# A decoder layer with routed experts: router product in plain float32, one-hot rows made by whole-tile comparisons, table matmuls two steps later

### What is the reference?

```python
def reference(x, ctx_2048, W_qkv, W_out, b_out, Wq, Wk, Wv, router_weight, gate_proj, up_proj, down_proj):
    # x, ctx_2048: (4, 512, 512) float32
    x = x + attn(layernorm(x))            # 16 heads of 32, window of 128, rotary
    x = x + xattn(layernorm(x), ctx_2048) # 32 heads of 16, rms-normed q and k
    x = x + moe(layernorm(x))
    return x

def moe(x, router_weight, gate_proj, up_proj, down_proj):   # E, I, TOPK = 64, 192, 8; CAP = 256
    logits = xf @ router_weight                              # (2048, 512) @ (512, 64)
    probs = softmax(logits)
    topw, topi = top_k(probs, TOPK)
    topw = topw / topw.sum(axis=-1, keepdims=True)
    flat_e = topi.reshape(-1)
    order = argsort(flat_e)
    se, tok = flat_e[order], order // TOPK
    pos = arange(m * TOPK) - starts[se]
    valid = pos < CAP
    xe = zeros((E, CAP, d)).at[se, pos].set(xf[tok], mode='drop')
    h = silu(einsum('ecd,edi->eci', xe, gate_proj)) * einsum('ecd,edi->eci', xe, up_proj)
    ye = einsum('eci,eid->ecd', h, down_proj)
    contrib = where(valid[:, None], ye[se, min(pos, CAP - 1)], 0.0) * flat_w[order][:, None]
    return zeros((m, d)).at[tok].add(contrib)
```

### What does the change do?

- The router product is four plain float32 matmuls per token tile, on the transposed tile as VectorE copied it (`take_turned`), in place of twelve on high and low parts. The split of the tile (ScalarE, VectorE) and of the router weights goes.
- The one-hot blocks of a tile are made by three instructions over 128x1024 float16 elements, two comparisons of two tensors and one multiplication, in place of 16 instructions over 128x128. The place k is the innermost index, so the table matmuls read their operands with a stride of 8 elements. `column` and `row` become float16, and columns are counted from 1.
- The table matmuls of a tile stand two steps behind its one-hot rows; the last four tiles are laid on two steps.
- The gates of a batch are scaled ahead of that step's one-hot rows, and the loads of the fourth expert's weights are issued with those of the second and third.
- The semaphores at the end of each stage are cleared by five engines, a fifth each.

```diff
@@ -65,8 +65,28 @@
         with self.nc.Block() as block:
             @block.sync
             def _(sp):
-                for s in self.sems:
+                for s in self.sems[0::5]:
                     sp.sem_clear(s)
+
+            @block.tensor
+            def _(pe):
+                for s in self.sems[1::5]:
+                    pe.sem_clear(s)
+
+            @block.vector
+            def _(dve):
+                for s in self.sems[2::5]:
+                    dve.sem_clear(s)
+
+            @block.scalar
+            def _(act):
+                for s in self.sems[3::5]:
+                    act.sem_clear(s)
+
+            @block.gpsimd
+            def _(pool):
+                for s in self.sems[4::5]:
+                    pool.sem_clear(s)
 
 
 def product(pe, out, hi_l, lo_l, hi_r, lo_r, chunks, part=None, stop=True):
@@ -629,15 +649,13 @@
         m = Phase(nc, ctx, "xa")
         wh = m.sb("wh", [P, 3, C, D], F32R)
         wl = m.sb("wl", [P, 3, C, D], F32R)
-        rh = m.sb("rh", [P, C, E], F32R)
-        rl = m.sb("rl", [P, C, E], F32R)
+        rw = m.sb("rw", [P, C, E])
         m.sems += w_w
         kT = m.sb("kT", [P, PAIRS, S], F32R)
         qT = m.sb("qT", [P, PAIRS, S], F32R)
         tri = m.sb("tri", [P, P], BF16)
         ones = m.sb("ones", [P, P], BF16)
-        from0 = m.sb("from0", [P, P], F16)
-        from1 = m.sb("from1", [P, P], F16)
+        from1 = m.sb("from1", [P, P, TOPK], F16)
         first = m.sb("first", [P, E])
         token1 = m.sb("token1", [P, NT])
         sizes = (8 * S, 2 * T * H2 * (D2 + 1), 2 * D, D, H2, H2, H2, H2, 2 * H2, 2 * H2)
...
@@ -723,21 +738,19 @@
                 dve.memset(ones[:], 1.0).then_inc(w_k, 1)
                 dve.wait_ge(w_c, 48)
                 dve.tensor_copy(tri[:], table_c[:, 0]).then_inc(w_k, 1)
-                dve.tensor_copy(from0[:], table_c[:, 1]).then_inc(w_k, 1)
-                dve.tensor_scalar(from1[:], table_c[:, 1], 1.0, None, ALU.add).then_inc(w_k, 1)
-                dve.tensor_scalar(first[:], table_c[:, 1, 0:E], float(CAP), 1.0, ALU.mult, ALU.add).then_inc(w_k, 1)
+                dve.tensor_scalar(from1[:], table_c[:, 1].unsqueeze(2).to_broadcast([P, P, TOPK]), 1.0, None, ALU.add).then_inc(w_k, 1)
+                dve.tensor_scalar(first[:], table_c[:, 1, 0:E], float(CAP), float(P + 1), ALU.mult, ALU.add).then_inc(w_k, 1)
                 dve.tensor_scalar(token1[:], token1[:], 1.0, None, ALU.add).then_inc(w_k, 1)
                 for n in range(3 * C):
                     dve.wait_ge(w_hi, n + 1)
                     dve.tensor_tensor(wl[:, n // C, n % C], banks[n % len(banks)], wh[:, n // C, n % C].bitcast(F32),
                                       ALU.subtract).then_inc(w_lo, 1)
-                dve.wait_ge(w_hi, 3 * C + 1)
-                dve.tensor_tensor(rl[:], rw[:], rh[:].bitcast(F32), ALU.subtract).then_inc(w_lo, 1)
+                dve.wait_ge(w_r, 16)
 
         xs = stage[:, 0:2 * T * D].rearrange("p (i t d) -> p i t d", i=2, t=T)
         hl = stage[:, 2 * T * D:2 * T * D + 2 * C * P].bitcast(F32R).rearrange("p (i c q) -> p i c q", i=2, c=C)
         token_at, row_at = [stage[:, 2 * T * D + 2 * C * P * i:2 * T * D + 2 * C * P * (i + 1)].bitcast(F16)
-                            .rearrange("p (i k q) -> p i k q", i=2, k=TOPK) for i in range(2)]
+                            .rearrange("p (i q k) -> p i q k", i=2, k=TOPK) for i in range(2)]
         st6 = m.sb("st6", [P, 2, T, 6])
         mv = m.sb("mv", [P, 2, T, 2])
         ve = m.sb("ve", [P, 2, T])
...
@@ -765,8 +777,8 @@
         run = m.sb("run", [P, 3, E], BF16)
         picked = m.sb("picked", [P, T, TOPK])
         fold = m.sb("fold", [P, T, TOPK])
-        column = m.sb("column", [P, NT, TOPK])
-        row = m.sb("row", [P, NT, TOPK])
+        column = m.sb("column", [P, NT, TOPK], F16)
+        row = m.sb("row", [P, NT, TOPK], F16)
         table = pr[:, 1, 0:P]
 
 
@@ -810,9 +822,9 @@
             return pos_step(b) + 1
 
         def hot_step(n):
-            return STEPS * (B - 1) + 2 * (n + 1 + n // (2 * T)) if n < NT - T else pos_step(B - 1) + 1
-
-        WALK = range(begin(0, 0) - 2, STEPS * B + 13)
+            return STEPS * (B - 1) + 2 * (n + 1 + n // (2 * T)) if n < NT - T else pos_step(B - 1) + 1 + n % T // 2
+
+        WALK = range(begin(0, 0) - 2, STEPS * B + 14)
         TILES = [(n, j) for n in range(B) for j in range(KQ)]
         ROUTED = [(b, t) for b in range(B) for t in range(T)]
 
...
@@ -969,13 +978,12 @@
                 for r in at(rn_step, w, ROUTED):
                     store_normal(*r)
                 if w == rn_step(B - 1, T - 1):
-                    load_weights(range(1, 3))
+                    load_weights(range(1, weights_of.AHEAD))
                 for b in range(B):
                     if w == gate_step(b):
                         store_gates(b)
                 for n, t in at(lambda n, t: rn_step(n - 2, t), w, [(n, t) for n in range(2, B) for t in range(T)]):
                     load_x(n, t)
-            load_weights(range(3, weights_of.AHEAD))
             for t in range(T):
                 sp.wait_ge(st_x[t], 16 * B)
                 sp.wait_ge(st_n[t], 16 * B)
@@ -1044,16 +1052,9 @@
                 if kind == "x":
                     at_least(act, s_pr, number(b, j) - 1)
                     act.activation(xh[:, j % 2], b0[:], ACT.Copy).then_inc(s_high, 1)
-                elif kind == "kn":
-                    k = number(b, j)
-                    at_least(act, st_h, 32 * k)
+                else:
+                    at_least(act, st_h, 32 * number(b, j))
                     act.activation(hl[:, 0], b0[:], ACT.Copy).then_inc(s_high, 1)
-                else:
-                    k = b * T + j
-                    before = (b, j - 2) if own_bank("route", b) else divmod(k - 1, T)
-                    if before[0] >= 0 and before[1] >= 0:
-                        act.wait_ge(s_b0, USE["logits", *before] + 1)
-                    act.activation(route_split(b, j)[0], route_bank(b, j), ACT.Copy).then_inc(s_high, 1)
 
             def squares(n, j, i):
 
...
@@ -1190,13 +1191,14 @@
             def low(kind, b, j):
 
                 dve.wait_ge(s_high, HIGH[kind, b, j] + 1)
-                if kind == "x":
-                    hi, lo, bank = xh[:, j % 2], xl[:, j % 2], b0[:]
-                elif kind == "kn":
-                    hi, lo, bank = hl[:, 0], hl[:, 1], b0[:]
-                else:
-                    (hi, lo), bank = route_split(b, j), route_bank(b, j)
-                dve.tensor_tensor(lo, bank, hi.bitcast(F32), ALU.subtract).then_inc(s_free, 1)
+                hi, lo = (xh[:, j % 2], xl[:, j % 2]) if kind == "x" else (hl[:, 0], hl[:, 1])
+                dve.tensor_tensor(lo, b0[:], hi.bitcast(F32), ALU.subtract).then_inc(s_free, 1)
+
+            def take_turned(b, t):
+                dve.wait_ge(s_b0, USE["route", b, t] + 1)
+                if t >= 2:
+                    dve.wait_ge(s_b0, USE["logits", b, t - 2] + 1)
+                dve.tensor_copy(turned_x[:, t % 2], route_bank(b, t)).then_inc(s_free, 1)
 
             def take_out(b, g):
                 k = b * G + g
@@ -1245,9 +1247,9 @@
                     last = dve.max(picked[:, t], code[:, t])
                 last.then_inc(s_pick, 1)
                 dve.wait_ge(s_pick, b + 1)
-                dve.tensor_scalar(fold[:], picked[:], 1.0 / P, -(P + 1) / 2 / P, ALU.mult, ALU.add).then_inc(s_fold, 1)
+                dve.tensor_scalar(fold[:], picked[:], 1.0 / P, -(3 * P + 1) / 2 / P, ALU.mult, ALU.add).then_inc(s_fold, 1)
                 dve.wait_ge(s_fold, b + 1)
-                dve.tensor_scalar(column[:, tiles], fold[:], ROUND, ROUND, ALU.add, ALU.subtract).then_inc(s_slot, 1)
+                dve.tensor_scalar(column[:, tiles], fold[:], ROUND, ROUND - 1, ALU.add, ALU.subtract).then_inc(s_slot, 1)
                 dve.wait_ge(s_slot, 2 * b + 1)
                 dve.scalar_tensor_tensor(row[:, tiles], column[:, tiles], -float(P), picked[:], ALU.mult, ALU.add).then_inc(s_slot, 1)
 
@@ -1265,12 +1267,10 @@
                 dve.wait_ge(s_slot, 2 * (n // T + 1))
                 if n >= 2:
                     dve.wait_ge(s_tab, n - 1)
-                for k in range(TOPK):
-                    dve.tensor_scalar(row_at[:, i, k], from1[:], row[:, n, k:k + 1], None, ALU.is_equal)
-                for k in range(TOPK):
-                    last = dve.tensor_scalar(token_at[:, i, k], from0[:], column[:, n, k:k + 1], token1[:, n:n + 1],
-                                             ALU.is_equal, ALU.mult)
-                last.then_inc(s_hot, 1)
+                dve.tensor_tensor(token_at[:, i], from1[:], column[:, n:n + 1].to_broadcast([P, P, TOPK]), ALU.is_equal).then_inc(s_col, 1)
+                dve.tensor_tensor(row_at[:, i], from1[:], row[:, n:n + 1].to_broadcast([P, P, TOPK]), ALU.is_equal)
+                dve.wait_ge(s_col, n + 1)
```

(33 more changed lines are left out.)

### What does the profiler show before the change?

The page is one execution under the profiler, slowest core; times in us unless marked ns, Lnnn a source line. Parts: engine busy times, 40 slices in busy tenths (PEclk is TensorE's granted clock), DMA queues, the critical chain, the costliest instruction groups (busy, mean ns, idle before and its releaser), DMA issues. The chain is left out here.

```text
span 1761.9 us, 28899 instructions
## 1 busy us (share of the span) xinstructions
PE 1443.3 (82%) x9667; PEld 1066.1 (61%) x9667; DVE 1052.7 (60%) x2102; ACT 980.6 (56%) x1982; POOL 771.0 (44%) x494
## 2 busy tenths in 40 slices
PE   3988898989966578988988856672999999999990
PEld 2777776777744444444444323242899999999880
DVE  4667576666636524344444453445888888888880
ACT  3555454545532246755755733431777787777770
POOL 2444343443432024434434400001577777777762
PEclk9999899989987989999999976775999999999995
DMA  8000000000012581691681670033799999999986
GB/s 308 1 25 13 13 25 25 13 13 25 7 36 72 116 147 56 116 188 37 111 180 35 110 123 1 4 128 120 212 300 291 301 301 296 296 299 288 294 169 120
DMA packets 133108, 229.82 MB, mean 130 GB/s; under 512 B 17865, under 2 KB 51145, under 8 KB 132496
## 3 DMA queue, kind: packets, MB, share of 16 engines
q1 hardware_dynamic: 103184, 154.98, 32.3%
q0 software_dynamic: 29248, 72.53, 18.6%
q10 hardware_dynamic: 576, 0.98, 0.2%
HBM read 163.78 MB, written 71.83 MB: 134 GB/s over the span
## 5 line engine op out<-in xcount | busy, mean ns | idle before, releaser
L1038 ACT ACTIVATE shared<-xa_ring 128x1024 f32<-128x1024 f32 x256 | 247.2, 1029 | 142.9 <-PE xa_ring L1420 142.6
L1000 POOL TENSOR_TENSOR shared<-shared,xa_half 128x32 f32<-128x32 f32 x24 | 130.3, 5429 | 244.7 <-DVE shared L1159 244.7
L282 POOL TENSOR_TENSOR sa_prob<-sa_prob,sa_rinv 128x1024 f32<-128x1024 f32 x64 | 121.3, 1896 | 247.5 <-DVE sa_rinv L445 247.5
L1587 POOL DMA_INDIRECT ex_xg<-xn,token x128 | 169.3, 1322 | 86.5 <-issue 56.8
L340 ACT ACTIVATE sa_prob<-sa_sc_ps,sa_nmax 128x256 f32<-128x256 f32 x256 | 118.0, 473 | 113.4 <-DVE sa_nmax L432 113.4
L75 PE MATMUL ex_ba<-ex_xh,ex_wh 128*128 128x256 f32 x512 | 150.8, 295 | 5.8 <-DVE ex_xl L1701 3.7
L1432 PE MATMUL xa_out<-shared 128*17 128x512 f32 x1024 | 148.4, 654 | 0.6 <-ACT shared L1038 0.4
L76 PE MATMUL ex_ba<-ex_xl,ex_wh 128*128 128x256 f32 x512 | 146.1, 285 | 0.0
L77 PE MATMUL ex_ba<-ex_xh,ex_wl 128*128 128x256 f32 x512 | 146.0, 285 | 0.0
L1688 DVE TENSOR_TENSOR ex_wl<-shared,ex_wh 128x1024 fp32r<-128x1024 f32 (+1 forms) x128 | 116.9, 955 | 41.0 <-ACT ex_wh L1631 40.9
L432 DVE TENSOR_REDUCE sa_nmax<-sa_sc_ps 128x2 f32<-128x512 f32 x128 | 83.1, 687 | 67.6 <-PE sa_sc_ps L577 67.6
(11 more groups left out here) (235 smaller groups left out, 4024.4 us busy)
## 6 DMA issues: line engine op xcount, KB each, us to landing
shared<-in_L_ffn_gate_proj_dram SPq DMA_DIRECT2D x64, 384.0 KB
shared<-in_L_ffn_up_proj_dram SPq DMA_DIRECT2D x64, 384.0 KB
turned<-stage SPq DMA_DIRECT2D x64, 256.0 KB, 2.8
shared<-in_L_ffn_down_proj_dram SPq DMA_DIRECT2D x64, 256.0 KB
xa_kT<-turned SPq DMA_DIRECT2D x96, 128.0 KB, 7.3
xa_qT<-turned SPq DMA_DIRECT2D x96, 128.0 KB, 9.0
shared<-in_L_ffn_down_proj_dram SPq DMA_DIRECT2D x64, 128.0 KB
sa_x<-in_x_dram SPq DMA_DIRECT2D x16, 256.0 KB, 2.8
```

Source lines behind the costliest of these rows:

```text
L282: pool.tensor_tensor(prob[:, 4 * g:4 * g + 4, :], prob[:, 4 * g:4 * g + 4, :], rinv[:, 4 * g:4 * g + 4].unsqueeze(2).to_broadcast([P, 4, 2 ...
L1000: pool.tensor_tensor(power[:, i], ms[:, i], half[:], ALU.pow).then_inc(s_pw, 1)
L1038: act.activation(prob[:, w % 2, 2 * i:2 * i + 2, :], ring[i][:], ACT.Exp, scale=D2 ** -0.5).then_inc(s_ex[i], 1)
L1587: pool.indirect_dma_start(out=xg[:, e % RING, j, :], out_offset=None, in_=xn3, in_offset=bass.IndirectOffsetOnAxis(token[:, at:at + 1], 0))\
```

### How long did it take before?

| what | before |
|---|---|
| median of three (lowest to highest) | 1760.61 us (1759.91 to 1761.31) |
| the profiled execution: own time, span | 1763.67 us, 1761.9 us |
| TensorE, VectorE, ScalarE, GpSimd busy | 82%, 60%, 56%, 44% |
| mean granted TensorE clock | 0.914 |
| first one-hot token block of the first tile (L1271) | 1022.3 us |
| exponentials of the last step end | 1165.3 us |
| the last table result (L1281) starts | 1207.64 us |
| experts' first instruction on ScalarE (L1631) | 1216.40 us |

### Did it help?

Faster: a run takes 3.9% less time than it did.

The changed kernel takes 1691.54 us (1689.02 to 1691.87), where the kernel before took 1760.26 us beside it: ratio 0.9609, 95% interval 0.9592 to 0.9626, so 68.7 us less. The span of the profiled execution fell by 72.2 us, from 1761.9 to 1689.7 us.

| stretch | before | after | difference |
|---|---|---|---|
| start to the load of the context (end of self-attention) | 523.4 | 515.6 | -7.8 |
| from there to the store of the third batch's sums | 497.2 | 498.4 | +1.3 |
| last batch: to the store of the fourth batch's sums | 148.6 | 96.8 | -51.8 |
| tail: to the experts' first instruction on ScalarE | 47.2 | 35.9 | -11.3 |
| experts, to the end | 545.5 | 543.0 | -2.6 |

A forecast was written before the change was run, and what follows sets the result against it. It took TensorE's waits for VectorE's blocks in cross-attention's last batch, and a serial tail, as the bound: 40 + 8 + 3 + 4 + 7 - 4 + 2 = 60 us saved, so 1700 us, between 1682 and 1724 us.

The forecast's parts named there:

- The wait: Last batch: nearly all 49.4 us of TensorE waiting for one-hot blocks before twelve tiles' table matmuls goes; 40 us counted as gain.
- the deduction: Last batch: ScalarE's two exponentials set the shortest step, so some saved wait returns as TensorE waiting there; 40 us counted.
- The clock, 8 us: Last batch: the clock fell to 0.50 between waits, 1.00 after them; denser work should keep it up, saving 8 us.
- Strided operands, 4 us back: Table matmuls: reading strided operands may cost back 4 us of the gain.
- The prediction's own way to a slower kernel: Strided operands slow 128 table matmuls by 0.4 us each, dearer router matmuls, clock at half: about 1768 us; slower 0.02.
- Tail, router product, 3 us: Tail: plain router matmuls and the shorter split save perhaps 0.8 us on each of four tiles, 3 us.
- Tail, blocks, 4 us: Tail: three wide instructions take 1.5 to 2.5 us per tile instead of 3.25 us of VectorE; four tiles save 4 us.
- Clearing, 5 us and 2 us: Five engines clearing semaphores save 5 us between the last table result and the experts, 2 us at other stage ends.
- Router products of the earlier batches, 2 us gained: Earlier batches: the changed router products give 2 us.

### Why was the prediction right, and which of its terms were off?

The prediction said 1700 us, in a range from 1682 to 1724 us, by a sum of 60 us. The change made the kernel 68.7 us faster, 1691.5 us. Below, the last batch is the stretch from the store of the third batch's sums to that of the fourth, in which the table matmuls of twelve tiles stand, and the tail is what follows up to the experts' first instruction. The main cause is the one it named: the table matmuls no longer stand in the step in which VectorE makes their one-hot blocks. With only that moved, two steps later (and the last four tiles laid on two steps), the old kernel went from 1755.1 to 1687.3 us, a ratio of 0.9608, which is the ratio of the whole change (0.9609). With only that taken back, the changed kernel went to 1733.1 us. Once the distance is there, the other parts of the change cancel in sum: a loss of 14.8 us in the last batch against gains in the tail and in the clearing of semaphores.

- **The wait.** The 49.4 us of waiting were to go, and 40 us of them to be gained, the rest coming back as TensorE waiting for ScalarE. Right in size: with the distance alone TensorE's wait for the blocks fell from 49.4 to 0.9 us, and all of its idle time in the last batch from 54.1 to 10.8 us, by 43.3 us; in the changed kernel it fell to 7.3 us, by 46.8 us. The reason given for the deduction missed: that ScalarE's exponentials set the shortest step was read from 11.42 us of them in a stretch said to be 15 us, which is 16 us long, and TensorE's wait for them was 2.9 us before, 3.5 us with the distance alone and 1.7 us in the changed kernel. There TensorE set the pace, busy for 89.6 of 96.8 us, ScalarE for 56.0 us. That 40 came out near 43 is in that part luck.
- **The clock, 8 us.** Mis-sized. The granted clock of the last batch rose from 0.76 to 1.00 with the distance alone, and the same matmuls took 23.3 us less, about three times the term. With a wait of some 4 us in twelve of the batch's 32 steps, much of the work between the waits had run at 1.2 instead of 2.4 GHz. A wait's price is thus not only its length: here 43.3 us of idle time taken away came with 23.3 us less busy time, about 5 us for every 10 us. The Trainium skill's page "TensorE: Matmul & The Clock Gate", section "What's actually happening", says that the throttled state is the default and that activity releases it; the rise from 0.76 to 1.00 when the idle time went agrees.
- **Strided operands, 4 us back.** Mis-sized by a factor of more than four, and the weakest step. With the place k innermost, so that the matmuls step over eight elements, eight table matmuls of a tile take 2.06 us; with k outermost, in the otherwise same kernel, 0.62 us, and the last batch shrank from 96.8 to 77.6 us. In the groups of instructions that is 24.6 against 7.4 us, 17.2 us for twelve tiles, 0.18 us a matmul. The prediction's own way to a slower kernel, 0.4 us on each of these matmuls, a clock that stays at half and a dearer router product, did not come: 0.18 us, a clock of 0.95, and 1.73 instead of 2.57 us for the router product of a tile. The Trainium skill's page "SBUF — State Buffer", in the section "Door 1: The DMA port swizzle", says that accesses which each cross to a new line of 16 bytes pay a penalty, and that one can stride for free as far as 8 elements of bf16, which is as wide as float16; a step of 8 such elements is exactly one line. This kernel's matmuls at that step are 3.3 times as dear: that agrees with the penalty, and the step of 8 itself is not free here. Smaller steps were not run.
- **Tail, router product, 3 us.** Right: from the first router matmul of the tail to the first result behind all four tiles' products 3.5 us less, 7.5 instead of 11.0 us, both at half clock.
- **Tail, blocks, 4 us.** Right: from the slot positions (`row`) to the table's result 13.8 us became 10.3 us. VectorE's part of a tile fell from 3.1 to 1.6 us, the lower end of the 1.5 to 2.5 us expected; TensorE's strided matmuls, one tile every 1.9 us, then set the pace.
- **Clearing, 5 us and 2 us.** Near in sum, 5.5 us for 7. About 4.5 us went between the table and the experts, of which the clearing by five engines is 3.2 us (measured alone); the remaining 1.3 us are not the clearing by that run, and the earlier issue of the fourth expert's loads was not run alone. At the end of self-attention it gave 1.3 us (5.5 to 4.2 us from the last store's issue to the context load), behind the program's last store 1.0 us (30.3 to 29.4 us). The experts' whole stretch was 542.6 to 543.9 us in all kernels that share the clearing and 545.3 to 545.6 us in those that don't, about 2 us, of which half has no cause that the runs show.
- **Router products of the earlier batches, 2 us gained.** Wrong: nothing is gained there. The three batches took 498.3 to 499.5 us in the four kernels with the plain product, and 496.8 to 498.7 us in three profiles without it; a fourth without it, with the shared clearing alone, had 502.6 us, so this stretch varies by more than the term. At full clock the plain product takes 1.1 us per tile and the twelve on parts took 1.5 us; that 0.4 us did not show.

The sum hides this: the last batch was predicted at 40 + 8 - 4 = 44 us and gave 51.8 us, made of a gain of 66.6 us by the distance and a loss of 14.8 us by all else (82.1 against 96.8 us). The wide comparisons as built, with k innermost, made the kernel slower: with the narrow ones put back, and contiguous operands, it took 1671.6 us, 20 us less than the 1691.5 us of the change. The two were timed against before at 1755.1 and 1760.3 us; by their ratios to it, 0.9522 and 0.9609, the difference is about 15 us. Some of either figure is the clock in the head of the tail, which stood at 0.74 in the one and 0.52 in the other.

One part of the 72 us between the two profiled spans belongs to no part of the change that I can name: the profile of before ended self-attention 6.5 us later, and a second profile of the same kernel took 3 us off that. The prediction's sum had no such term; the times of 1760.3 and 1691.5 us are medians of several executions and may hold some of it.

### What carries over to other kernels?

Where TensorE waits for another engine in the same step, try moving the consumer to a later step (two here; one was not tried) before making the producer faster: this alone gave the whole gain, and it paid once as idle time and again as clock. When a layout is chosen to speed up one engine, price what it does to the reader: here 17 us of VectorE's time off the critical path was bought with 17 us of TensorE's on it. Once the distance was there, the cheapest block-making in VectorE was not worth anything in the last batch; what counted was the form in which TensorE read the blocks. Only in the tail, where TensorE has no other work, did it pay: 10.3 us for four tiles against 14.2 us with narrow blocks.

### What did the runs show of the hardware?

- Matmuls of 128x128 float16 with both operands at a step of 8 elements (16 bytes): 2.06 us for eight, against 0.62 us for eight contiguous ones, both at full clock. At half clock the strided ones took 2.06 us too and the contiguous ones 1.03 us, so the strided ones gained nothing from the faster clock.
- Two-tensor float16 comparisons over 128x1024: 682 ns where the broadcast operand's innermost run is 8 contiguous elements, 1219 ns where its innermost step is 0. The Trainium skill's page "VectorE: DVE Perf Modes", section "What auto-detection actually checks", gives the doubled rate of a two-source operation when every tensor is 16-bit with a step of one or minus one. The ratio of 1.8 agrees.
- Router product of one tile: 1.73 us in plain float32 at half clock (6.93 us for four tiles) against 2.57 us for the twelve on high and low parts; at full clock 1.1 against 1.5 us.
- Clearing a stage's semaphores with one engine instead of five cost 3.2 us behind cross-attention, 1.3 us behind self-attention and 1.0 us at the end of the program.
- TensorE's granted clock in the last batch: 0.76 with twelve waits of 49.4 us in all, 0.82 with 29.6 us of them, 1.00 with 0.9 us; in the other kernels that have the distance it was 0.95 to 0.98.
